# Scan layer of a macaron block on one core: projections at the start, gates, B products and output projection placed differently

### Which function is being tuned?

```python
x_b, res = split(layernorm(x) @ in_proj_w.T + in_proj_b)        # 256 channels each
x_b = silu(conv1d_depthwise(x_b) + conv_b)                      # called u in the kernel
delta, b, c = split(x_b @ x_proj_w.T, [8, 24])                  # 8, 16 and 16 columns
delta = softplus(delta @ dt_proj_w.T + dt_proj_b)
a = -exp(A_log)                                                 # 256 x 16
# for each batch, channel d and state n, over time t:
#   h[t] = exp(delta[t] * a[n]) * h[t-1] + delta[t] * b[t, n] * u[t]
#   y[t] = sum over n of h[t] * c[t, n]
y = (y + x_b * D_param) * silu(res)
x = x + y @ out_proj_w.T + out_proj_b
```

### What does the change do?

Six edits, all in the scan layer and the first steps after it.

1. The delta projection of unit 1 leaves the start. `dt_proj` of units 1, 2, 3 now stand at steps 7, 11 and 15, all through bk23 and `take_z`. The addition that stood at each of these steps is put off: at steps 8, 12 and 16 two additions follow the spread. In its place at the start the x projection of batch 1, chunk 0, is made, one channel half on each side of the second `take_off`.
2. Softplus of unit 1 joins that of unit 2 after step 12; that of unit 3 moves to step 28, with its own pair of table loads. DVE takes scan 1 before the product of step 2. The casts for batch 1 come a step later each.
3. The gates of units 0 to 2 move from DVE to POOL. POOL can't read PSUM, so ACT first copies the sum to `ysb` (`take_sum`, after the exponential of state 4 of the next unit); POOL multiplies after its C product of state 6. The next unit's first addition waits for the copy (`y`) instead of the gate. The last gate stays on DVE.
4. The B product of state 15 in units 1 and 2 moves from POOL to DVE, with a `spread_B` on PE for it.
5. `out_proj` and `out_add` work in quarters of 512 tokens: quarter 0 before the last three additions; 1, 2, the transposes and 3 behind them.
6. The waits of the last layer count four updates instead of two.

```diff
--- before.py
+++ after.py
...
```diff
-        POOL_EVERY = 4
+        def on_pool(k):
+            return k % 4 == 3 and (k % NS < NS - 1 or k // NS in (0, len(UNITS) - 1))
+
+        def pooled(k):
+            return sum(on_pool(e) for e in range(k))
...
-                if k == 0:
-                    spread_times_du(1)
-                if i > 0 and n == 3:
-                    gate_sum(i - 1)
+                if k < 2:
+                    spread_times_du(k + 1)
             dve.wait_ge(m2["scan"], STEPS)
             for k in range(STEPS - 2, STEPS):
                 dve.wait_ge(c_rep[k // 4 % 3], 16 * (k // 12 + 1))
...
-            def out_add(b):
-                dve.wait_ge(m2["op"], b + 1)
+            def out_add(c):
+                b, r = c // CPB, c % CPB
+                dve.wait_ge(m2["op"], c + 1)
                 dve.wait_ge(m2["bias"], b + 1)
-                nc.vector.tensor_tensor(xs(b * L, L), dA[b][:, :], xs(b * L, L), ALU.add).then_inc(m2["xupd"], 1)
+                nc.vector.tensor_tensor(xs(c * CH, CH), dA[b][:, r * CH:(r + 1) * CH], xs(c * CH, CH), ALU.add
+                                        ).then_inc(m2["xupd"], 1)
 
             out_add(0)
             n_ter1.first(dve, 0)
-            gate_sum(len(UNITS) - 1)
+            dve.wait_ge(m2["sum"], STEPS)
+            last_b, last_h = UNITS[-1]
+            nc.vector.tensor_tensor(g[:, last_h, last_b * L:(last_b + 1) * L], bk01[:, :],
+                                    g[:, last_h, last_b * L:(last_b + 1) * L], ALU.mult).then_inc(m2["yg"], 1)
             n_ter1.second(dve, 0)
+            out_add(1)
             n_ter1.first(dve, 1)
-            out_add(1)
+            out_add(2)
+            out_add(3)
 
...
+            def gate(i):
+                b, h = UNITS[i]
+                pool.wait_ge(m2["y"], i + 1)
+                nc.gpsimd.tensor_tensor(g[:, h, b * L:(b + 1) * L], ysb[:, :], g[:, h, b * L:(b + 1) * L], ALU.mult
+                                        ).then_inc(m2["yg"], 1)
 
...
-                if k % POOL_EVERY == POOL_EVERY - 3:
+                if k + 2 < STEPS and on_pool(k + 2):
                     spread_times_du(k + 2)
...
+                if i > 0 and n == 6:
+                    gate(i - 1)
                 if i < len(UNITS) - 1 and n == 12:
                     delta_u(i + 1)
...
             x_proj(pe, 0, 1)
             dt_proj(0)
             take_off(0, 4 * NS, m2["hi"])
-            dt_proj(1)
+            x_proj(pe, 1, 0, [0])
             take_off(0, 2 * NS, m2["mid"])
+            x_proj(pe, 1, 0, [1])
 
...
                 if k == 0:
-                    pe.wait_ge(m2["delta"], HV)
-                elif k == 8 or k == 12:
+                    pe.wait_ge(m1["g"], NC * HV)
+                elif k in (8, 12, 16):
                     pe.wait_ge(m2["zc"], k // 4 - 1)
...
                 elif k % NS == 0:
-                    pe.wait_ge(m2["yg"], k // NS)
+                    pe.wait_ge(m2["y"], k // NS)
...
-                if k < CPB:
-                    x_proj(pe, 1, k)
-                if k == 2:
+                if k == 1:
+                    x_proj(pe, 1, 1)
+                if k == 4:
                     take_off(1, 4 * NS, m2["hi"])
-                if k == 4:
                     take_off(1, 2 * NS, m2["mid"])
-                if k == 7:
-                    dt_proj(2)
-                if k == 11:
-                    dt_proj(3)
-                if k >= LAG:
+                if k in (7, 11, 15):
+                    dt_proj(k // 4)
+                if k in (8, 12, 16):
+                    add_state(k - LAG - 1)
+                if k >= LAG and k not in (7, 11, 15):
                     add_state(k - LAG)
...
-            def out_proj(b, between=None):
+            def out_proj(c):
+                b, r = c // CPB, c % CPB
                 pe.wait_ge(m2["scan"], STEPS - 1 + b)
                 pe.wait_ge(m2["yg"], (b + 1) * HV)
-                for t in range(TPB):
+                for t in range(r * TPC, (r + 1) * TPC):
...
             for k in range(STEPS - LAG, STEPS):
                 if k == STEPS - 3:
                     out_proj(0)
                 add_state(k)
-            out_proj(1, lambda: transposes(pe, ter1.ln, ter1.xT, 0))
+            out_proj(1)
+            out_proj(2)
+            transposes(pe, ter1.ln, ter1.xT, 0)
+            out_proj(3)
...
+            def take_sum(i):
+                act.wait_ge(m2["sum"], NS * (i + 1))
+                if i > 0:
+                    act.wait_ge(m2["yg"], i)
+                else:
+                    act.wait_ge(m2["dt"], HV)
+                    act.wait_ge(c_out[0], 16)
+                nc.scalar.copy(ysb[:, :], bk01[:, :]).then_inc(m2["y"], 1)
...
+                if k in (6, 10, 14):
+                    take_z((k + 2) // 4 - 1)
+                if i > 0 and n == 4:
+                    take_sum(i - 1)
+                if k in (12, NS + 12):
                     nc.scalar.preload_act_table(ACT.Softplus)
-                    softplus(2)
-                    softplus(3)
+                    if k == 12:
+                        softplus(1)
+                        softplus(2)
+                    else:
+                        softplus(3)
                     nc.scalar.preload_act_table(ACT.Exp)
 
```

### What does the profiler show before the change?

How to read it: one execution, slowest core, us unless ns; L and a number is a source line. 1 busy time by engine, 2 the same in 40 slices (tenths; PEclk the granted TensorE clock), 3 DMA queues, 4 the chain that set the end, 5 groups by cost and what they waited for, 6 DMA issues and landing times.

```text
span 560.7 us, 10095 instructions
## 1 busy us (share of the span) xinstructions
PE 484.0 (86%) x3872; PEld 296.4 (53%) x3872; DVE 441.9 (79%) x888; ACT 266.5 (48%) x414; POOL 302.9 (54%) x228
## 2 busy tenths in 40 slices
PE   7999898999999999999697789687769886978994
PEld 3876676787777767776232333233223332336764
DVE  4577779676668567667968989989998998997753
ACT  1345556555555523656787545333333333330742
POOL 3248300203000011567324897989998999992574
PEclk8999999979899889999987789979889987999998
DMA  8000000000000000000019733335353435100011
GB/s 216 2 0 3 4 2 1 4 2 4 1 2 4 1 0 2 2 0 2 0 60 395 313 151 150 150 151 224 150 224 151 169 150 224 56 1 0 2 38 39
DMA packets 12322, 42.74 MB, mean 76 GB/s; under 512 B 2857, under 2 KB 8754, under 8 KB 10226
## 3 DMA queue, kind: packets, MB, share of 16 engines
q1 hardware_dynamic: 11458, 41.56, 19.4%
q10 hardware_dynamic: 816, 0.53, 0.3%
HBM read 40.78 MB, written 1.31 MB: 75 GB/s over the span
## 4 chain that ended last, share of the span: by engine, by line
PE 44%; DVE 25%; issue 16%; POOL 8%; ACT 6%; DMA 1%; POOLq 0%; DVEq 0%; ACTq 0%
DVE hst L1050 10%; PE bk L441 6%; PE bk L447 6%; PE bk L710 5%; PE bk L696 5%; PE bk L1184 4%; PE bk L683 3%; DVE xnT L278 3%; PE bk L671 2%; ACT bk L1262 2%; POOL hC L1115 2%; ACT g L842 2%; POOL dBu L1099 2%; DVE dBu L1021 1%; PE bk L939 1%
## 5 line engine op out<-in xcount | busy, mean ns | idle before, releaser
L1115 POOL TENSOR_TENSOR hC<-hst,rows 128x1024 f32<-128x1024 f32 x62 | 144.6, 2351 | 23.0 <-DVE hst L1050 18.6
L1050 DVE TENSOR_TENSOR_SCAN hst<-bk,dBu 128x1024 f32<-128x1024 f32 x64 | 144.3, 2276 | 1.5 <-POOL dBu L1099 1.4
L1184 PE MATMUL bk<-hC,ident 128*128 128x512 f32 x256 | 131.1, 649 | 8.4 <-DVE g L1029 8.4
L1262 ACT ACTIVATE bk<-delta,aneg 128x1024 f32<-128x1024 f32 x64 | 71.5, 1118 | 115.9 <-DVE hst L1050 115.7
L285 POOL TENSOR_TENSOR veps<-mv,lneps 128x4 f32<-128x4 f32 x24 | 5.7, 238 | 166.1 <-DVE mv L257 166.0
L1184 PEld LDWEIGHTS bk<-hC,ident 128*128 128x128 f32 x256 | 52.9, 209 | 62.6 <-issue 55.5
L520 ACT ACTIVATE rows<-bk 128x512 f32<-128x512 f32 x64 | 38.1, 597 | 63.9 <-PE bk L441 63.9
L1021 DVE TENSOR_TENSOR dBu<-bk,du 128x1024 f32<-128x1024 f32 x48 | 57.8, 1204 | 8.1 <-PE bk L1164 7.9
L566 DVE TENSOR_REDUCE smax<-bk 128x4 f32<-128x512 f32 x64 | 43.7, 683 | 25.4 <-PE bk L683 25.4
L842 ACT COPY g<-bk 128x512 f32<-128x512 f32 x64 | 37.4, 584 | 48.9 <-PE bk L696 48.4
L1164 PE MATMUL bk<-s,sel 96*128 96x512 bf16 x96 | 31.9, 417 | 31.9 <-DVE dBu L1021 30.3
(11 more groups left out here) (172 smaller groups left out, 749.5 us busy)
## 6 DMA issues: line engine op xcount, KB each, us to landing
rows<-c_rows SPq DMA_DIRECT2D x16, 2048.0 KB, 7.1
rows<-c_rows SPq DMA_DIRECT2D x4, 1024.0 KB, 9.6
x<-in_x_dram SPq DMA_DIRECT2D x4, 256.0 KB, 4.7
out_dram<-x SPq DMA_DIRECT2D x4, 256.0 KB, 2.3
wmoe<-in_w_dram ACTq DMA_DIRECT2D x2, 256.0 KB, 5.0
wup<-in_upT_dram SPq DMA_DIRECT2D x1, 256.0 KB
wdn<-in_downT_dram SPq DMA_DIRECT2D x1, 256.0 KB
wproj<-in_in_wT_dram SPq DMA_DIRECT2D x1, 256.0 KB
```

Source lines behind the costliest of these rows:

```text
L1050: nc.vector.tensor_tensor_scan(hst[k % 3][:, :], dA[k % 2][:, :], dBu[k % 3][:, :], 0.0, ALU.mult, ALU.add).then_inc(m2["scan"], 1)
L1115: nc.gpsimd.tensor_tensor(hC[k % 4][:, :], hst[k % 3][:, :], crep[:, k % 12, :], ALU.mult).then_inc(m2["hC"], 1)
L1184: last = nc.tensor.matmul(bk01[:, r * CH:(r + 1) * CH], ident[:, :], hC[k % 4][:, r * CH:(r + 1) * CH], start=(k % NS == 0), stop=(k % NS ...
L1262: nc.scalar.activation(dA[k % 2][:, :], delta[:, i, :], ACT.Exp, scale=aneg[:, h * NS + n:h * NS + n + 1]).then_inc(m2["dA"], 1)
```

### What were the times without the change?

| what | value |
|---|---|
| median of three runs | 562.82 us (561.72 to 563.26) |
| the profiled execution | 562.47 us, its span 560.7 us |
| mean granted PE clock over the span | 0.929 |
| PE busy | 484.0 us (86%) |
| DVE busy | 441.9 us (79%) |
| ACT busy | 266.5 us (48%) |
| POOL busy | 302.9 us (54%) |
| scan stage, first scan's start to last scan's end | 299.9 to 506.6 us |

### What was expected?

Vector sets the pace, with PE and GpSimd nearly level. Start and unit 0 -1.0, units 1 to 3 -5.9, end -1.1: together -8.0 from 562.5 gives 554.5 us, forecast band 553 to 557, range 550.8 to 559.2.

### Faster or slower?

Change in run time: -1.3%.

| | before | after |
|---|---|---|
| median of the runs | 562.27 us (557.07 to 563.26, 4 runs) | 551.47 us (548.81 to 554.94, 4 runs) |
| profiled execution, its span | 562.47 us, 560.7 us | 548.81 us, 547.1 us |
| mean granted PE clock | 0.929 | 0.952 |

The ratio is 0.9865, with a 95% interval of 0.9816 to 0.9915: faster by 5 to 10 us. (The ratio means 7.6 us; the medians themselves lie 10.8 us apart.) The forecast was 554.5.

The account below looks back on a forecast made before the run.

Parts of the forecast that it names:

- rival (a): Unit 0: PE keeps full clock, so the two new waits total 0.65 instead of 3.5 us; 551.6 us, chance 0.20.
- The start, -0.9 and -0.8: Layer start: first scan 0.9 us sooner with the projection gone; 0.8 saved by taking scan 1 before product 2.
- Unit 0, -2.8 and +3.5: Unit 0: old wait at step 12 goes, -2.8 us; new waits of 1.0 at step 9 and 2.5 at 13.
- The end at half clock throughout: Unit 0 rival: both addition pairs wholly at half clock, waits 8.1 instead of 3.5 us; 559.1 us, chance 0.17.
- Step 16: 0: Unit 0, third projection: no new wait behind step 16's spread, as the skip product lies in front; 0 us.
- -2.5 for the gates: Units 1 to 3: Vector loses the gate and nearly all the PE wait behind it, about -2.5 us a unit.
- +0.6 for the fourth B product on Vector: Units 1 and 2: product costs Vector 1.13 us, its wait for POOL saves 0.55; +0.6 us each.
- rival (c): Middle units: GpSimd becomes the bound if its operations take 2.36 us or more; 556.6 us at 2.40, chance 0.05.
- The wait at the unit's start, 0.2: Starts of units 1 to 3: first addition still at half clock, next spread 0.2 us late for Vector.
- step 27, 0.45: Unit 1: GpSimd's B product for step 27 comes late behind the gate, costing Vector 0.45 us.
- Rival (d): Starts of units 1 to 3: PE stays at half clock, 3.8 us a unit; slower, 565.9 us, chance 0.04.
- The end, -1.1: After the last scans: quartered output projection brings the gate 1.5 us sooner, of which 1.1 us remains at the end.

Follow-up runs that it names:

- e1: The changed kernel repeated without any edit: 551.0 us, ratio 0.9844 against the kernel before.
- e5: The kernel before, profiled once more without any edit, a single execution: 558.22 us.
- e7: The kernel before with only the gates of units 0 to 2 moved to ACT's copy and POOL: 557.58 us, ratio 0.9949 against before.
- e9: The changed kernel with the output projection and its addition in halves again: 554.45 us, ratio 0.9915 against before.
- e4: The changed kernel with the first three gates back on Vector, B product of state 15 staying there: 558.39 us, ratio 0.9977 against before.
- e12: The changed kernel run and traced a third time, no edit: 553.27 us, ratio 0.99 against before.
- e10: The changed kernel with unit 1's delta projection ahead of the first step again, its Softplus too: 555.04 us, ratio 0.9918 against before.
- e8: The changed kernel with the B product of state 15 of units 1 and 2 back on POOL: 558.72 us, ratio 0.9942 against before.
- e6: The changed kernel with a zero-matrix product behind each delta projection of unit 0: 552.37 us, ratio 0.9846 against before.
- e3: The changed kernel with the postponed addition at steps 10, 14, 18 instead of 8, 12, 16: 551.88 us, ratio 0.988 against before.
- e11: The changed kernel with zero-matrix products behind unit 0's delta projections and gates after POOL's C product of state 9: 553.25 us, ratio 0.9882 against before.

### Why was the prediction right, and where it wasn't?

**The sum.** -8.0 for the layer and what follows; the three traces of after against the two of before give -7.7 on average. By stages, from the convolution to scan 17, from there to scan 63 and behind it, it was -1.1, -5.75 and -0.8 for a forecast of -1.0, -5.9 and -1.1.

The predicted time of 554.5 lies 3 us above the median of 551.47. The five traces suggest where from: their first column averages 288.75 in before and 285.86 in after, 2.9 us that no step of mine deals with, and that vanish over all fourteen traces (288.8 and 288.5). The median falls on the 551.6 of rival (a), full clock in unit 0, but that is chance: in no trace did both pairs of additions, at steps 8 and 12, keep the full clock.

**The start, -0.9 and -0.8.** From the convolution to scan 0 it took 1.55 less in the first pair of traces, but 0.5 to 0.7 less in the other two; scans 0 to 3 took 10.20 instead of 10.74 and 11.66, 0.5 to 1.5. Together -1.1 to -2.9, for -1.7. The mechanism holds, the clock decides how much of it one sees: in after the subtraction took 0.62 us and the half x projection behind it 1.60, in e1 1.03 and 2.04.

**Unit 0, -2.8 and +3.5.** The old wait of 2.84 is gone, but it was 1.76 in two other traces (e5, e7). The new waits: predicted 0, 1.0, 2.5 and 0 at products 6, 9, 13 and 17; measured 0, 1.80, 1.75, 1.17 in the long set and 0.4, 0.33, 1.5, 0 in the short one. Sums of 4.7 and some 2.2 around 3.5. That the average of the stage comes out at the forecast is luck: single traces give -0.1 and about -1.7, and none has the split of 1.0 and 2.5. The bounds were sound: with the pair at full clock (3.60) the wait is 0.32, inside 0.1 to 0.55. The end at half clock throughout never came, since the pair takes 5.29 at most instead of nearly 7. The term that failed is "Step 16: 0", at least in part. I had named the skip product as cover, but in after and e9 the pair behind the spread of step 16 is as long as the others (5.15 and 5.23 us), and product 17 waited 1.17; in e1, e4 and e12 it took 3.60 and nothing waited. And in the short set there is a wait at product 6 that I hadn't listed. Edit 1 as a whole, which I had valued at its start alone, brought 0.2 us by e10 against the traces with long waits, and up to 1.9 against those with short ones.

**The gates and the B product: the total right, the split wrong.** I had -2.5 for the gates, +0.6 for the fourth B product on Vector, -1.9 for a middle unit. It came to -2.12 (51.74 to 49.62), and 49.6 is Vector's own work: 16 x 2.18 + 13 x 1.13 = 49.6, no waits. But the four cases of unit 2 are

```
                          B of state 15 on POOL    on Vector
gates on Vector                51.74 (before)      52.30 (e4)
gates on ACT and POOL          50.80 (e7, e8)      49.62 (after)
```

The B product on Vector costs 0.56 while the gates are there, which is my +0.6, and gains 1.17 once they are gone. The gates bring 0.94 alone and 2.68 with it. (The second trace of before has 51.50 in the first place, which makes it 0.8 for the B product and 0.7 for the gates alone.) The step that failed is the count of POOL: I counted its 21 operations (48.5 us) with both edits done and found room, and then priced the gates as if that room had been there without the B product. With 22 it is 50.8, and POOL is the bound; that is rival (c), right for the gates alone and wrong for the whole. The total of a middle unit came out because it is a count of Vector's work with both edits done, and the wrong split cancels in it. Vector does as many products in units 1 and 2 as before (12 and a gate, now 13); nearly all that was won there is waits, 1.46 for PE and 0.48 for POOL.

The rule of the Trainium skill (Trainium Architecture — The Big Picture, The five engines, in one table) that GpSimd is no place for streaming elementwise work, being 2x slower, has its ratio borne out (2.36 against 1.20 us). As a verdict on the gates it fails, as they gain time in every pair above. What the slower engine costs shows in e7: 22 such operations are more than a unit holds, and the gates gain 0.94 instead of 2.68.

**The wait at the unit's start, 0.2, and step 27, 0.45.** The first addition now waits 0.52 for ACT's copy and still runs at half clock (3.62 us), as the earlier trace rows did (3.75). But it starts at 357.79, and Vector doesn't wait at all. The timeline of PE in the kernel after:

```profile
356.67 0.60 PE L1173 MATMUL bk<-s,sel 96*128 96x512 bf16 x2 [2.38 <-DVE dBu L1026]
357.79 3.62 PE L1193 MATMUL bk<-hC,ident 128*128 128x512 f32 x4 [0.52 <-ACT ysb L1271]
361.24 0.60 PE L1173 MATMUL bk<-s,sel 96*128 96x512 bf16 x2
361.68 3.60 PE L1193 MATMUL bk<-hC,ident 128*128 128x512 f32 x8
```

Rival (d), half clock through the unit's start, is out: by 361.68 the pair runs at 3.60. Step 27 came as predicted in e1 and e12 (0.49, 0.48). What I left out of the sum, though rival (c) names it, is scan 63: unit 3 keeps its fourth B product on POOL. In after POOL runs from the C product of step 52 (461.42) to the end of that B product (491.47) without a gap, 13 operations of 2.31 us with the gate among them, and the last scan waits 0.46.

**The end, -1.1.** Measured -0.85. The gate moved by 1.4 (9.17 to 7.79 us after the last scan's start), for 1.5; the first up projection by 1.3, for 1.55. But by e9 only 0.36 at the third up projection belongs to the quarters. The rest, about 0.5, is a shift of the mark: the last scan itself is late by that 0.46, while PE and POOL aren't. The term of 1.1 for the quarters was therefore three times too large. Its first step failed: I gave them 1.5 at the gate, and they brought 0.85 (8.64 to 7.79), so 0.7 at the first up projection, of which the normalisation took 0.36 (I had allowed 0.45).

### What carries over to other kernels?

When two edits load and unload the same engine, count that engine's operations for every combination of them, since the price of one can change its sign with the other: here +0.6 became -1.2. Cut the traces at fixed points ahead of, inside and behind the changed stage before explaining a time; of 13.6 us between two profiled executions, 6.15 lay where nothing had changed. And a wait that hangs on the matmul clock needs several traces, as one may show 1.8 us and the next 0.3.

### What did the runs show of the hardware?

The same instructions ahead of the layer took 283.67 to 294.50 us in fourteen executions on one core (to 291.39 without e4), and the granted clock over the span roughly went with it (0.958 in e1, 0.924 in e4). The Trainium skill (TensorE: Matmul & The Clock Gate, What's actually happening) says that the number of slow matmuls varies from run to run of the same kernel, and puts the penalty of the ramp to full clock below 1% of a typical span. The first is seen here, as the same eight passes took 5.29 us in after and 3.60 in e12. The second is about a ramp, and no run here measures one by itself; the whole spread ahead of the layer is 7.7 us, or 1.4% of 560, without e4.

With PE busy throughout a window of 2 us, the clock can still be at half. In e9 PE has 1.05 us of work between 530.40 and 532.40, where it waits for a normalisation, at a clock of 1.00; the down projection that follows ran at 0.83 and then 0.50:

```profile
530.40:532.40 2.00, 1.05 (x8) 0.97 (x8) 1.90 (x8) 2.00 (x5) 0.38 (x1) 1.00 0.46 131
532.40:534.40 2.00, 1.98 (x15) 1.98 (x16) 0.87 (x2) 1.18 (x3) 1.88 (x2) 0.83 0.00 0
534.40:536.40 2.00, 2.00 (x11) 2.00 (x11) 1.70 (x6) 0.00 (x0) 1.92 (x3) 0.50 0.00 0
```

Ten of the fourteen traces have the same gap and no such drop: this down projection took 3.74 us in them, and 5.36 or 5.37 in e3, e7, e9 and e11. What settles it, and which set of waits unit 0 gets, stays open; with the zero products of e6 it got the short one, which e1 and e12 have without them.
